# A transformer block on one core: chosen experts by scattered rows, with the feed-forward inside the second attention

**Profiler page.** One profiled execution on the slowest core, in us unless ns is written; L12 is line 12 of the kernel. 1 busy time (PEld: TensorE's weight loads), 2 busy tenths in 40 slices (PEclk: granted clock), 3 DMA queues, 4 the chain that ended last, 5 costly groups with the idle time before them and its releaser, 6 DMA issues. The chain is left out here.

```text
span 1058.7 us, 20641 instructions
## 1 busy us (share of the span) xinstructions
PE 1027.1 (97%) x8223; PEld 859.6 (81%) x8223; DVE 687.3 (65%) x1909; ACT 705.3 (67%) x1214; POOL 259.3 (24%) x317
## 2 busy tenths in 40 slices
PE   6789999999999999999999999999799999999998
PEld 5767778777877778777877778777699999999998
DVE  4845566556655666556655566556478788787875
ACT  3377888788887888787887888788443434434342
POOL 3522223223322323323332223234111111111110
PEclk7799999999999999999999999999999999999999
DMA  7030000000000000000000000000000000000000
GB/s 255 16 115 2 1 2 1 2 1 1 1 1 2 1 6 6 7 7 11 7 6 6 6 12 6 6 2 1 1 11 11 21 12 17 16 11 21 11 21 11
DMA packets 22975, 17.22 MB, mean 16 GB/s; under 512 B 1322, under 2 KB 21376, under 8 KB 22880
## 3 DMA queue, kind: packets, MB, share of 16 engines
q1 hardware_dynamic: 18240, 13.37, 4.1%
q10 hardware_dynamic: 4240, 2.13, 0.7%
q0 software_dynamic: 400, 0.41, 0.1%
HBM read 13.81 MB, written 2.10 MB: 15 GB/s over the span
## 5 line engine op out<-in xcount | busy, mean ns | idle before, releaser
L418 ACT COPY attn_V<-attn_ring 64x512 f32<-64x512 f32 x512 | 297.5, 581 | 109.9 <-PE attn_ring L534 102.2
L366 POOL TENSOR_TENSOR attn_P<-attn_P,attn_inv 128x1024 f32<-128x1024 f32 x64 | 122.0, 1907 | 392.7 <-DVE attn_inv L437 392.7
L428 DVE TENSOR_REDUCE attn_top<-two_banks 128x16 f32<-128x1024 f32 x64 | 78.4, 1225 | 171.9 <-PE two_banks L515 171.9
L501 PE MATMUL attn_ring<-s_hi,A_hi 128*128 128x256 f32 x512 | 149.4, 292 | 8.4 <-PEq L608 4.5
L389 ACT COPY attn_G<-attn_ring 128x512 f32<-128x512 f32 x256 | 138.3, 598 | 20.2 <-PE attn_ring L503 8.0
L986 ACT ACTIVATE ff_eh<-ff_hps 128x512 f32<-128x512 f32 x128 | 76.5, 598 | 112.2 <-PE ff_hps L1163 108.7
L503 PE MATMUL attn_ring<-s_hi,A_lo 128*128 128x256 f32 x512 | 146.0, 285 | 0.0
L502 PE MATMUL attn_ring<-s_lo,A_hi 128*128 128x256 f32 x512 | 144.9, 283 | 0.0
L556 PEld LDWEIGHTS attn_ops<-attn_V,attn_PT 128*64 128x64 f32 x2048 | 110.5, 137 | 24.2 <-issue 22.6
L556 PE MATMUL attn_ops<-attn_V,attn_PT 128*64 128x128 f32 x2048 | 125.9, 276 | 1.3 <-ACT attn_PT L389 1.3
L515 PE MATMUL two_banks<-attn_G,hT 128*64 128x512 f32 x512 | 124.0, 605 | 0.7 <-ACT attn_G L389 0.7
(11 more groups left out here) (131 smaller groups left out, 1909.3 us busy)
## 6 DMA issues: line engine op xcount, KB each, us to landing
set_x<-in_x ACTq DMA_DIRECT2D x4, 512.0 KB, 14.8
c_in<-in_ctx SPq DMA_DIRECT2D x16, 128.0 KB, 2.1
x<-in_x SPq DMA_DIRECT2D x16, 128.0 KB, 2.1
out<-x SPq DMA_DIRECT2D x16, 128.0 KB, 1.8
set_w<-in_L_xcond_attn_wq SPq DMA_DIRECT2D x2, 512.0 KB, 7.7
set_w<-in_L_xcond_attn_wk SPq DMA_DIRECT2D x2, 512.0 KB, 8.0
set_w<-in_L_xcond_attn_wv SPq DMA_DIRECT2D x2, 512.0 KB, 9.0
set_wo<-in_L_xcond_attn_wo SPq DMA_DIRECT2D x2, 512.0 KB, 11.8
```

What stands on the lines that cost most here:

```text
L366: nc.gpsimd.tensor_tensor(pr[:], pr[:], inv[p][:].unsqueeze(2).to_broadcast([P, H, S]), ALU.mult).then_inc(s_P, 1)
L418: ins = nc.scalar.copy(V[u][rows, 2 * p + b, QC * c:QC * c + QC, :], ring[(values[p] + i) % RING][rows, :])
L428: nc.vector.tensor_reduce(top[:], sc, AX_X, ALU.max).then_inc(s_top, 1)
L501: nc.tensor.matmul(out, A_hi[:, h, :], s_hi_buf[u][:], start=True, stop=False)
```

**Old kernel.**

| what | value |
|---|---|
| time, median of 3 | 1,061.15 us (1,059.74 to 1,062.83) |
| profiled execution | 1,060.56 us, its span 1,058.7 us |
| TensorE (PE) busy | 1,027.1 us, 97% |
| ScalarE (ACT) busy | 705.3 us, 67% |
| VectorE (DVE) busy | 687.3 us, 65% |
| GpSimd (POOL) busy | 259.3 us, 24% |
| mean granted TensorE clock | 0.981 of full speed |

**Reference program.**

```python
h1 = adaln(x, t, norm1_w, norm1_b)                    # x: layer-normed input
x = mha(h1, h1, attn1_...) + x                        # 16 heads of 64
h2 = adaln(x, t, norm2_w, norm2_b)
x = mha(h2, context, attn2_...) + x
h3 = adaln(x, t, norm3_w, norm3_b)
x = glu_ff(h3, ff_w1, ff_b1, ff_w2, ff_b2) + x        # (a * gelu(gate)) @ w2, inner width 512
...
logits = tokens @ router_w.T                          # tokens: layer norm of x; 8 experts
topk_vals, topk_idx = jax.lax.top_k(logits, 2)
weights = jax.nn.softmax(topk_vals, axis=-1)
out_all = gelu(tokens @ w1[e]) @ w2[e]                # inner width 256
output = sum over the two chosen e of weights * out_all[e]
```

**Modification.** Each token's normalised row is sent by an indirect DMA to two regions in device memory, one for each chosen expert, at a slot counted by a running rank. A later stage takes the regions in 72 tiles of 128 rows, reads the expert of a tile from a table into registers, runs that expert alone, scales the result and scatters it back by token; the two results are then loaded and added. Unused rows go to places past the tokens. The feed-forward and the routing move into the bodies of the second attention (from its third on, with three bodies behind the last), and one of the four ring banks becomes theirs; the four first-layer pieces stand around the second transposes, scores, values and weighted sum. All bodies, with or without feed-forward, get a new order on VectorE and GpSimd: the second sum of a softmax and its normalising move into the next body, and the bias is added by GpSimd. The core of the diff:

```diff
...
+    def send(self, pool, k):
+        nc, moe, D, row, slot = self.nc, self.moe, self.D, self.row[k % 2], self.slot[k % 2]
+        if k == 0:
+            pool.wait_ge(moe.s_filled, 32)
+        pool.wait_ge(self.s_slot, k + 1)
+        pool.wait_ge(self.s_share, k * 3 + 3)
+        nc.gpsimd.tensor_copy(row[:, :, 1, 0:D], row[:, :, 0, 0:D])
+        nc.gpsimd.tensor_copy(row[:, :, :, D:D + 1].bitcast(U32), moe.place_of[:, k * 2:k * 2 + 2, :].unsqueeze(3))
+        nc.gpsimd.tensor_copy(row[:, :, :, D + 1:D + 2], self.share[k % 2][:].unsqueeze(3)).then_inc(self.s_row, 1)
+        pool.wait_ge(self.s_row, k + 1)
+        for t in range(2):
+            for c in range(2):
+                pool.indirect_dma_start(moe.rows, bass.IndirectOffsetOnAxis(slot[:, t, c:c + 1], axis=0),
+                                        row[:, t, c, :], None).then_inc(self.s_sent[k % 2], 16)
...
+    def hidden(self, pe, k, c):
+        FB, GT, h_hi, h_lo = self.FB, self.GT, self.intake.s_hi[0], self.intake.s_lo[0]
         if c == 0:
             pe.wait_ge(self.intake.s_h, k + 1)
-        if c == 0 and first:
-            pe.wait_ge(self.s_split, 2 * len(self.pieces))
+        if c == 0 and k == 0:
+            pe.wait_ge(self.s_split, 2 * self.per_stage)
+            pe.wait_ge(self.s_load, 16 * 2)
         elif c == 0:
-            pe.wait_ge(self.s_xy, k)
-        elif not (first and c == 1):
-            pe.wait_ge(self.s_hid, k * FB + (c - 1))
+            pe.wait_ge(self.s_counts, k * 2)
+        else:
+            pe.wait_ge(self.s_hid, k * FB + c)
...
+    def rank(self, pe, k):
+        E = self.E
+        if k == 0:
+            pe.wait_ge(self.moe.s_const, 7)
+        pe.wait_ge(self.s_many, k * 2 + 2)
+        self.nc.tensor.matmul(self.bank[:, 0:2 * E], self.moe.below[:], self.many[:, 0:2, :], start=True, stop=False,
+                              skip_group_check=True)
+        self.nc.tensor.matmul(self.bank[:, E:3 * E], self.moe.ones[:], self.many[:, 0:3:2, :], start=False, stop=True,
+                              skip_group_check=True).then_inc(self.s_rank, 1)
...
+    def gates(self, act, k, c):
+        FB = self.FB
+        act.wait_ge(self.s_u, k * FB + (c + 1))
+        if k * FB + c >= 2:
+            act.wait_ge(self.s_hid, k * FB + (c - 1))
+        self.nc.scalar.activation(self.gate[:, c % 2, :], self.bank[:, 0:self.GT], ACT.Gelu,
+                                  bias=self.b1[:, FB + c:FB + c + 1]).then_inc(self.s_gate, 1)
...
+    def gated(self, dve, k, c):
+        dve.wait_ge(self.s_gate, k * self.FB + (c + 1))
+        self.nc.vector.scalar_tensor_tensor(out=self.hid[:, c, :], in0=self.bank[:, self.GT:2 * self.GT],
+                                            scalar=self.b1[:, c:c + 1], in1=self.gate[:, c % 2, :],
+                                            op0=ALU.add, op1=ALU.mult).then_inc(self.s_hid, 1)
...
+    def route(self, dve, k):
+        nc, E, GT = self.nc, self.E, self.GT
+        logits, best, place, placef, chosen, many = self.logits, self.best, self.place, self.placef, self.chosen, self.many
+        dve.wait_ge(self.s_lg, k + 1)
+        nc.vector.tensor_copy(logits[:], self.bank[:, GT:GT + 2 * E].rearrange("p (t e) -> p t e", e=E)).then_inc(self.s_lgs, 1)
+        dve.wait_ge(self.s_lgs, k + 1)
+        for t in range(2):
+            ins = nc.vector.max(best[:, t, :], logits[:, t, :])
+        ins.then_inc(self.s_best, 1)
+        dve.wait_ge(self.s_best, k + 1)
+        for t in range(2):
+            nc.vector.max_index(place[:, t, :], best[:, t, :], logits[:, t, :])
+        nc.vector.tensor_tensor(self.diff[:], best[:, :, 1], best[:, :, 0], ALU.subtract).then_inc(self.s_place, 1)
+        dve.wait_ge(self.s_place, k + 1)
+        nc.vector.tensor_copy(placef[:], place[:, :, 0:2]).then_inc(self.s_chosen, 1)
+        dve.wait_ge(self.s_chosen, k * 2 + 1)
+        if k == 0:
+            dve.wait_ge(self.moe.s_const, 7)
+        nc.vector.tensor_tensor(chosen[:], placef[:].unsqueeze(3).to_broadcast([P, 2, 2, E]),
+                                self.moe.iota[:].unsqueeze(1).unsqueeze(1).to_broadcast([P, 2, 2, E]),
+                                ALU.is_equal).then_inc(self.s_chosen, 1)
+        dve.wait_ge(self.s_chosen, k * 2 + 2)
+        nc.vector.tensor_tensor(many[:, 0:2, :], chosen[:, :, 0, :], chosen[:, :, 1, :], ALU.add).then_inc(self.s_many, 1)
+        dve.wait_ge(self.s_many, k * 2 + 1)
+        nc.vector.tensor_tensor(many[:, 2, :], many[:, 0, :], many[:, 1, :], ALU.add).then_inc(self.s_many, 1)
...
+    def slots(self, dve, k):
+        nc, E, filled_to, ratio, share = self.nc, self.E, self.moe.filled_to, self.ratio, self.share[k % 2]
+        dve.wait_ge(self.s_rank, k + 1)
+        nc.vector.tensor_tensor(self.ahead_of[:], self.bank[:, 0:2 * E].rearrange("p (t e) -> p t e", e=E),
+                                filled_to[:].unsqueeze(1).to_broadcast([P, 2, E]), ALU.add).then_inc(self.s_counts, 1)
+        dve.wait_ge(self.s_counts, k * 2 + 1)
+        nc.vector.tensor_tensor(filled_to[:], self.bank[:, 2 * E:3 * E], filled_to[:], ALU.add).then_inc(self.s_counts, 1)
+        nc.vector.tensor_tensor(self.spread[:], self.chosen[:], self.ahead_of[:].unsqueeze(2).to_broadcast([P, 2, 2, E]),
+                                ALU.mult).then_inc(self.s_spread, 1)
+        dve.wait_ge(self.s_ratio, k + 1)
+        nc.vector.tensor_scalar(self.denom[:], ratio[:], 1.0, None, ALU.add).then_inc(self.s_share, 1)
+        dve.wait_ge(self.s_spread, k + 1)
+        nc.vector.tensor_reduce(self.slotf[:], self.spread[:], AX_X, ALU.add).then_inc(self.s_slotf, 1)
+        dve.wait_ge(self.s_share, k * 3 + 1)
+        nc.vector.reciprocal(share[:, :, 0], self.denom[:]).then_inc(self.s_share, 1)
+        dve.wait_ge(self.s_slotf, k + 1)
+        nc.vector.tensor_copy(self.slot[k % 2][:], self.slotf[:]).then_inc(self.s_slot, 1)
+        dve.wait_ge(self.s_share, k * 3 + 2)
+        nc.vector.tensor_tensor(share[:, :, 1], share[:, :, 0], ratio[:], ALU.mult).then_inc(self.s_share, 1)
...
+        bank_of[t] = t % RING if n < FF_FROM else (t - start) % (RING - 1)
...
+            for n in range(BODIES):
+                z, f, r = third(n), feeds(n), routes(n)
+                intake_a, ka = intake_of(n + 2)
+                intake_b, kb = intake_of(n + 1)
+                if finishes(n - 1):
+                    residual(n - 2, 1)
+                if r is not None:
+                    ff.after_feed_forward(dve, r)
+                if z is not None:
+                    dve.wait_ge(s_y, 2 * (LAST - NG) + 2 * z + 2)
+                    intake3.statistics(dve, z)
+                if finishes(n):
+                    sums(n - 1, 1)
+                if r is not None:
+                    ff.normalised_x(dve, r)
+                if z is not None:
+                    intake3.normalised(dve, z, 0)
+                if intake_a:
+                    if intake_a is intakes[1]:
+                        dve.wait_ge(s_y, 2 * ka + 2)
+                    intake_a.statistics(dve, ka)
+                    intake_a.normalised(dve, ka, ka % 2)
+                if z is not None:
+                    intake3.modulate(dve, z, 0)
+                if attends(n):
+                    largest(n, 0)
+                if r is not None:
+                    ff.route(dve, r)
+                if attends(n):
+                    subtract(n, 0)
+                if n == 0:
+                    intake_b.modulate(dve, kb, kb % 2)
+                if r is not None:
+                    ff.slots(dve, r)
+                if finishes(n):
+                    residual(n - 1, 0)
+                if attends(n):
+                    sums(n, 0)
+                if f is not None:
+                    ff.gated(dve, f, 0)
+                    ff.gated(dve, f, 1)
+                if attends(n):
+                    largest(n, 1)
+                if f is not None:
+                    ff.gated(dve, f, 2)
+                if attends(n):
+                    subtract(n, 1)
+                if n > 0 and intake_b:
+                    intake_b.modulate(dve, kb, kb % 2)
+                if f is not None:
+                    ff.gated(dve, f, 3)
...
+            for n in range(BODIES):
+                f, r = feeds(n), routes(n)
+                if attends(n):
+                    now, kn = intake_of(n)
+                    pe.wait_ge(now.s_h, kn + 1)
+                    for j in range(G_JOBS):
+                        key(n, j)
+                if finishes(n):
+                    transpose_probabilities(n, 0)
+                if third(n) is not None:
+                    third_tokens(n)
+                if r is not None:
+                    ff.transpose_x(pe, r)
+                if attends(n):
+                    scores(n, 0)
+                if r is not None:
+                    ff.router_logits(pe, r)
+                if attends(n):
+                    values(n, 0, range(V_JOBS))
+                if r is not None:
```

(206 more changed lines are left out.)

999 lines of the change are left out of this document (450 added, 549 removed).

**Outcome.** Slower: a run takes 3.2% more time than it did.

The kernel takes 1,095.92 us (median of 4 runs, 1,095.45 to 1,096.23) where the kernel before takes 1,061.99 us beside it: a ratio of 1.0321, interval 1.0302 to 1.0341. It is 34 us slower; 1,050 us had been forecast. The profiled execution spans 1,093.7 us, 35 us more than that of before. TensorE is busy for 945.3 us, 81.8 us less than before, but it stands for 148.4 us (1,093.7 - 945.3) instead of 31.6 us. What it saves in work it loses, and more, in standing.

What follows compares the result with a forecast made beforehand. The kernel was taken as bound by TensorE. Set-up and first attention 400 us, second attention 456, bodies behind it 40, plan 10, tiles 115 and combining 28 summed to 1,049 us; predicted 1,050 us, range 985 to 1,115.

Steps and rivals of the forecast that it cites:

- TensorE's added work in a joined body: Second attention: feed-forward and routing join 14 bodies and add about 5.5 us of TensorE to each.
- the bodies behind the attention: Behind the second attention: three bodies without attention follow, latency-bound, about 40 us.
- The sum for the experts: Last stage: 211 us of dense expert products removed; 72 tiles 115 us, planning 10 us, combining and output 28 us.
- a round trip of load and scatter: Tiles: load, ScalarE three times, GpSimd scatter, only eight input buffers; 1.6 us a tile against 1.1 us of TensorE.
- The joined body: Second attention: 14 bodies of 29.5 us with feed-forward and routing, two of 21.5 us without, 456 us.
- The stalls: Joined bodies: one bank serves matmul, Gelu (475 ns) and gating (483 ns) four times; 2.5 us a body.
- Set-up and first attention: Start of the kernel, up to the second attention: 400 us.
- The warning: Joined bodies: VectorE's in-order routing holds up ring and scores, 33 us each, about 1,100 us; slower overall given 0.39.

Runs made afterwards that it cites:

- the single reorderings: On the changed kernel: routing behind the subtraction with rank product behind first weighted sum, 1,079.82 us; first-layer pieces 2 to 4 one place later, 1,077.63 us; both, 1,076.26 us.

**Why the prediction was wrong.**

**The main cause of the slower time is waiting in the attention bodies that took in the feed-forward and the routing: without most of it the kernel takes 1,059.4 us, and the loss of 34 us is gone.** Each of these joined bodies takes 31.3 us instead of 21.8 us. About 6.7 us of that are TensorE's added work (it is busy for 372.3 of 409 us, 28.5 us a body) and about 2.8 us are waits in a loop over TensorE, VectorE and ScalarE through one PSUM bank. With VectorE's steps for a later group moved behind the routing and the first-layer pieces moved one place later, no work left out, the body takes 28.8 us and the kernel 1,059.4 us instead of 1,095.9 us: 36.5 us. The first row maximum of body 18 and that of body 31 show where, first in the changed kernel, then with both moves, 407.4 and 374.2 us apart:

```profile
441.61 1.22 DVE L662 TENSOR_REDUCE attn_top<-two_banks 128x16 f32<-128x1024 f32 x1
849.00 1.23 DVE L662 TENSOR_REDUCE attn_top<-two_banks 128x16 f32<-128x1024 f32 x1 [0.20 <-PE two_banks L768]
```

```profile
445.29 1.23 DVE L664 TENSOR_REDUCE attn_top<-two_banks 128x16 f32<-128x1024 f32 x1
819.48 1.21 DVE L664 TENSOR_REDUCE attn_top<-two_banks 128x16 f32<-128x1024 f32 x1
```

So 33 us lie in these thirteen bodies; 6 us more lie behind them (2.6 us of that in the tile loop, which neither move touches), and 4 us are lost again ahead of them. Either of the two moves alone gives only 9 and 18 us, since the wait moves to the loop's other end; the first also loses some 11 us to falls of TensorE's clock (told in the last section).

The forecast of 1,050 us had such waits in it, and nearly at their size, 2.5 us a body. **It failed at two other terms of its sum, TensorE's added work in a joined body and the bodies behind the attention,** and so came out below the kernel before instead of above it.

- **The sum for the experts was right, in part by luck.** 211 us of dense expert products were to be replaced by tiles of 115 us, a plan of 10 us and combining of 28 us. In the trace the plan takes 15 us (from the end of the last send, issued at 937.60 us, to TensorE's first tile), the tiles 114 us (to the end of the last scatter's issue at 1,068 us) and the combining 26 us: 155 us against 153 us.

```profile
937.60 0.96 POOL L285 DMA_INDIRECT moe_rows<-ff_row,ff_slot  x1 [0.31 <-issue]
954.05 1.07 PE L1410 MATMUL two_banks<-ident,ex_xt 128*128 128x128 f32 x2 [22.42 <-DMA ex_xt<-moe_rows]
1067.06 0.96 POOL L1318 DMA_INDIRECT moe_back<-ex_yt,ex_xt  x1 [0.30 <-issue]
```

  A tile takes 1.6 us, as forecast, but not for the reason given, 1.1 us of TensorE stretched by a round trip of load and scatter. TensorE is busy for 100 of the tiles' 111 us, 1.4 us a tile, and between 960 and 1,060 us it waits for a tile's load for only 7.4 us:

```profile
PE two_banks L1410 <- DMA ex_xt<-moe_rows: 7.4, 11, 1.8
```

- **The joined body was priced too low: 29.5 us, that is 5.5 us of work and 2.5 us of stalls on top of 21.5 us; it takes 31.3 us.** Over 14 bodies that is 25 us, and 17 us of them are work: 6.7 us instead of 5.5 us, with the transposes, the router and the rank products among it. The stalls, 2.8 us instead of 2.5 us, were named in the right place, the one bank and its four turns of matmul, Gelu and gating, but as a sum of latencies; they are set by what stands in front of each step on in-order engines, for the two moves bring them to 0.6 us with the same four turns.
- **The bodies behind the attention were priced at 40 us and take 69 us** (869.5 to 938.6 us). There is little attention work left to hide the loop, TensorE runs mostly at the lower of its two clocks from 890 us on (a granted clock of 0.57 on average to 955 us), and the four turns lie bare (L304 begins a first-layer piece, L315 the second layer; in brackets the wait before and what ended it):

```profile
907.77 0.59 PE L340 MATMUL attn_ring<-ff_many,moe_ones 128*128 128x16 f32 x2
908.91 0.55 PE L304 MATMUL attn_ring<-s_hi,B_hi 128*128 128x256 f32 x1 [0.56 <-DVE moe_filled_to L428]
...
911.62 0.58 PE L304 MATMUL attn_ring<-s_hi,B_hi 128*128 128x256 f32 x1 [1.08 <-DVE ff_hid L362]
...
914.35 0.58 PE L304 MATMUL attn_ring<-s_hi,B_hi 128*128 128x256 f32 x1 [1.08 <-DVE ff_hid L362]
...
917.09 0.58 PE L304 MATMUL attn_ring<-s_hi,B_hi 128*128 128x256 f32 x1 [1.08 <-DVE ff_hid L362]
...
919.82 3.78 PE L315 MATMUL attn_ring<-ff_w,ff_hid 128*128 128x128 f32 x16 [1.08 <-DVE ff_hid L362]
```

  A piece comes every 2.73 us, and the second layer takes 3.78 us; in a joined body it takes 2.05 us. In the body before, at the higher clock, a piece came every 2.06 us (887.22, 889.28 and 891.34 us). With banks of their own for the last two groups the stretch from the first maximum of body 31 to the last send is 5 us shorter (83.3 instead of 88.6 us), with the two moves 3 us (80.6 instead of 84.0 us), so the shared bank explains little of these 69 us. That the rest is a true chain of dependent steps is not shown by a run; before each group's transposes TensorE waits 3 to 6 us for the layer norm, and 1.85 us before the rank product for the routing.
- **Set-up and first attention came to 390 us instead of 400 us.** The second attention's first keys begin at 389.4 us, in the kernel before at 396.0 us: some 4 us were rounding, the rest is the change. That it reaches into these bodies too had been overlooked: a body takes 21.2 us instead of 21.5 us, and the first one 3.2 us less. It isn't a wait that went, since TensorE is busy for the whole of 90 to 390 us in both traces; the 48 key products of a body take 5.6 us instead of 5.9 us, and why stays open.
- **The warning was nearer than the forecast.** That the routing steps on VectorE would hold up the bodies, to 33 us each and 1,100 us in all, was written down as the strongest way to a slower time. Its mechanism is half of the loop that was found; ScalarE's row in front of the Gelu is the other half.

Together these differences, 25 + 29 + 2 - 10 us, are the 46 us from the forecast's sum of 1,049 us to 1,095.9 us.

Why the kernel is not much faster even without these waits: with both moves and the last two groups' own banks (1,053.9 us) TensorE works for 938.5 us, 88.6 us less than before, but still stands for 111.7 us of a span of 1,050.2 us. Most of that lies in the bodies behind the attention, the plan and the combining, which come one after another with little left to fill them.

**What to carry to other kernels.**

When work is woven into a body that was full on one engine, follow the loop that it makes through its buffer, over every in-order engine, and add up what stands in front of each step there; busy shares of 70 and 72% (VectorE and ScalarE) hid 3 us of waiting in each body of 31 us. A loop has more than one end: relieving one moves the wait to the next, so the single reorderings of such an experiment don't add (16 and 18 us gave 20 us together, 9 and 18 us gave 36.5 us), and only relieving all ends at once shows what the waits cost. Count the bodies in which such a chain runs without its cover as serial time of their own.

**What the runs showed of the hardware.**

**VectorE waits for GpSimd on plain normalising.** From the timelines of VectorE and GpSimd in the changed kernel, L390 being the pair of normalisings:

```profile
655.18 0.25 DVE L674 RECIPROCAL attn_inv<-attn_total 128x16 f32<-128x16 f32 x1
655.54 2.22 DVE L390 TENSOR_SCALAR ff_row<-y,ff_xmv,ff_xrstd 128x128 f32<-128x128 f32 x2
```

```profile
655.51 1.91 POOL L567 TENSOR_TENSOR attn_P<-attn_P,attn_inv 128x1024 f32<-128x1024 f32 x1
```

The first of the two normalisings takes as long as GpSimd's product, up to 1,980 ns where the median is 344 ns; with the normalisings ahead of that product none takes over 349 ns. The profile counts this wait as busy time of VectorE. The Trainium skill, page "SBUF — State Buffer", section "Who interferes with whom", says that VectorE in a mode with two ports and GpSimd block each other, and that whichever issues second waits until the first is through; the durations agree.

**A change of ScalarE's table takes 1,283 ns here**, twice in each joined body (Exp, Gelu). The Trainium skill, page "ScalarE: Activation LUTs", section "Rules for kernel authors", budgets about 2.7 us for every switch to a different set, and by the page's section "What ACT_TABLE_LOAD costs" that is a load of about 1,283 ns and a drain of about 1,380 ns. The trace agrees on the load and shows no such drain: the load begins 0.02 us behind the copy before it, and the Gelu 0.02 us behind the load, so a switch costs 1.3 us here, and that decides.

**One scatter of 128 rows of 512 bytes keeps GpSimd for 957 ns** and lands 2.2 us after its issue (medians); where scatters follow at once, they start 1.26 us apart (1,064.54, 1,065.80 and 1,067.06 us). At that pace first and last of 72 would lie 89 us apart (an estimate), where they lie 105.6 us apart, so with these scatters the tile loop can shrink by some 16 us at most, however fast the other engines are.

**A wait of 2 us cost more than itself.** In the run that changed the order of VectorE and GpSimd alone (1,087.0 us) TensorE stood for 1.96 to 1.98 us before the second piece in twelve joined bodies, one after another. In seven of them a stretch at the lower of its two clocks followed: from 639.4 to 643.8 us the granted clock was 0.61 of 2.4 GHz on average, against 1.00 in the windows before and behind:

```profile
634.00:639.40 5.40, 3.48 (x46) 3.07 (x42) 3.11 (x19) 5.30 (x9) 1.43 (x2) 1.00 0.00 0
639.40:643.80 4.40, 4.34 (x14) 2.07 (x14) 1.87 (x4) 0.93 (x2) 2.61 (x5) 0.61 0.00 0
643.80:655.00 11.20, 11.20 (x101) 10.24 (x100) 7.49 (x23) 9.26 (x15) 5.57 (x9) 1.00 0.16 49
```

The scores took 2.83 us there, and 1.94 us in the next body, behind the same wait. Bodies in that run take 31.4 us (seven) or 29.8 us (five). In the changed kernel the scores take 1.94 us behind its waits of 1.44 us at the same place, and 3.07 us behind a single one of 1.99 us (at 826.58 us).
